# Mixture of experts in 29 tiles of 384 slots in place of 39 tiles of 256

### What is the reference?

```python
logits = einsum('bsd,ed->bse', x, W_router)
gates, indices = top_k(softmax(logits), 2)
gates = gates / sum(gates)
for each expert e:                       # weights is 0 where e was not chosen
    gate = silu(einsum('bsd,fd->bsf', x, W_gate[e]))
    up = einsum('bsd,fd->bsf', x, W_up[e])
    acc += weights[..., e, None] * einsum('bsf,df->bsd', gate * up, W_down[e])
```

### What does the change do?

A tile holds 384 slots in place of 256, and the number of tiles that covers the worst division falls from 39 to 29. A step is one block of the inner width for 384 slots (384 elements) in place of two blocks for 256 (512 elements), so a tile has four steps in place of two; the lag stays three steps. Waits that count steps are rescaled, and the table's comparisons use the new tile size.

```diff
-TILE = 256
+TILE = 384
+BLOCKS = TILE // P
 REGION = B * T
+REGION_TILES = -(-REGION // TILE)
 TILES = (B * T * TOPK + E * (TILE - 1)) // TILE
...
-    STEPS = 2 * TILES
+    STEPS = FT * TILES
     LAG = 3
-    EVAC = LAG + 2
+    EVAC = LAG + FT
...
-        rows = sb("rows", [P, 3, 2, 2, D], F16)
+        rows = sb("rows", [P, 3, BLOCKS, 2, D], F16)
...
-        hid = sb("hid", [P, 2, 512])
-        hid_hi = sb("hid_hi", [P, 4, 512], F16)
-        hid_lo = sb("hid_lo", [P, 4, 512], F16)
-        y = sb("y", [P, 3, 2, D])
+        hid = sb("hid", [P, 2, TILE])
+        hid_hi = sb("hid_hi", [P, 4, TILE], F16)
+        hid_lo = sb("hid_lo", [P, 4, TILE], F16)
+        y = sb("y", [P, 3, BLOCKS, D])
...
             def project(bank, which, t, f):
-                out = bank[:, f % 2 * TILE:(f % 2 + 1) * TILE]
+                out = bank[:, 0:TILE]
...
-                t, s = divmod(n, 2)
-                if s == 0:
+                t, f = divmod(n, FT)
+                if f == 0:
...
-                for f in (2 * s, 2 * s + 1):
-                    last = project(gate_ps[n % 2], 0, t, f)
-                last.then_inc(gate_ready, 1)
+                project(gate_ps[n % 2], 0, t, f).then_inc(gate_ready, 1)
...
-                for f in (2 * s, 2 * s + 1):
-                    w_hi, w_lo = (w_out[:, t % 3, i, f, :] for i in range(2))
-                    for a in range(2):
...
+                w_hi, w_lo = (w_out[:, t % 3, i, f, :] for i in range(2))
+                for a in range(BLOCKS):
...
-                if n >= EVAC and n % 2 == 1:
-                    take_y((n - EVAC) // 2)
+                if n >= EVAC and (n - EVAC) % FT == 0:
+                    take_y((n - EVAC) // FT)
```

More of the change, by code:

```diff
@@ L46 @@
 ONE_ROW = 2 * UG
-ROUTE_CONST = (("expert", E), ("region", E), ("steps", REGION // TILE), ("upto", E * E), ("tile", TILES))
+ROUTE_CONST = (("expert", E), ("region", E), ("steps", REGION_TILES), ("upto", E * E), ("tile", TILES))
 def constants():
@@ L86, in constants @@
     upto = (np.arange(E)[None, :] <= np.arange(E)[:, None]).astype(np.float32)
-    route = {"expert": np.arange(E), "region": np.arange(E) * REGION, "steps": np.arange(REGION // TILE) * TILE, "upto": upto.reshape(-1),
+    route = {"expert": np.arange(E), "region": np.arange(E) * REGION, "steps": np.arange(REGION_TILES) * TILE, "upto": upto.reshape(-1),
              "tile": np.arange(TILES)}
@@ L1298, in dispatch_phase @@
         count = sb("count", [P, E])
-        above = sb("above", [P, E, REGION // TILE])
+        above = sb("above", [P, E, REGION_TILES])
         blocks = sb("blocks", [P, E])
@@ L1499, in table @@
                 link(nc.vector.tensor_tensor(count[:], pos_ps[:, 0:E], c["region"], ALU.subtract))
-                steps = [P, E, REGION // TILE]
+                steps = [P, E, REGION_TILES]
                 link(nc.vector.tensor_tensor(above[:], count[:, :, None].to_broadcast(steps), c["steps"][:, None, :].to_broadcast(steps),
@@ L1569, in experts_phase @@
         w_out = sb("w_out", [P, 3, 2, FT, D], F16)
-        rows = sb("rows", [P, 3, 2, 2, D], F16)
+        rows = sb("rows", [P, 3, BLOCKS, 2, D], F16)
         hT = sb("hT", [P, 2, 2, TILE], F16)
-        th = sb("tanh", [P, 2, 512])
-        half = sb("half", [P, 2, 512])
-        hid = sb("hid", [P, 2, 512])
-        hid_hi = sb("hid_hi", [P, 4, 512], F16)
-        hid_lo = sb("hid_lo", [P, 4, 512], F16)
-        y = sb("y", [P, 3, 2, D])
+        th = sb("tanh", [P, 2, TILE])
+        half = sb("half", [P, 2, TILE])
+        hid = sb("hid", [P, 2, TILE])
+        hid_hi = sb("hid_hi", [P, 4, TILE], F16)
+        hid_lo = sb("hid_lo", [P, 4, TILE], F16)
+        y = sb("y", [P, 3, BLOCKS, D])
         move = sb("move", [P, B * NT * TOPK, E])
@@ L1618, in load_in @@
                 if t >= 3:
-                    sp.wait_ge(up_ready, 2 * (t - 2))
+                    sp.wait_ge(up_ready, FT * (t - 2))
                 sp.dma_start(w_in[:, t % 3].rearrange("p w i f d -> p (w i f d)"),
@@ L1624, in load_out @@
                 if t >= 3:
-                    sp.wait_ge(down_done, 2 * (t - 2))
+                    sp.wait_ge(down_done, FT * (t - 2))
                 sp.dma_start(w_out[:, t % 3].rearrange("p i f d -> p (i f d)"),
@@ L1676, in gate_up @@
                     pe.wait_ge(silu_ready, n - 1)
-                for f in (2 * s, 2 * s + 1):
-                    last = project(gate_ps[n % 2], 0, t, f)
-                last.then_inc(gate_ready, 1)
+                project(gate_ps[n % 2], 0, t, f).then_inc(gate_ready, 1)
                 if n >= 2:
                     pe.wait_ge(hid_ready, n - 1)
-                for f in (2 * s, 2 * s + 1):
-                    last = project(up_ps[n % 2], 1, t, f)
-                last.then_inc(up_ready, 1)
+                project(up_ps[n % 2], 1, t, f).then_inc(up_ready, 1)
             def down(n):
-                t, s = divmod(n, 2)
-                if s == 0:
+                t, f = divmod(n, FT)
+                if f == 0:
                     pe.wait_ge(w_out_loaded[t % 3], 16 * (t // 3 + 1))
@@ L1692, in down @@
                 pe.wait_ge(lo_ready, n + 1)
-                for f in (2 * s, 2 * s + 1):
-                    w_hi, w_lo = (w_out[:, t % 3, i, f, :] for i in range(2))
[L1695 to L1700, removed]
+                w_hi, w_lo = (w_out[:, t % 3, i, f, :] for i in range(2))
+                for a in range(BLOCKS):
+                    slots = slice(a * P, (a + 1) * P)
+                    out = down_ps[t % 2][:, slots]
+                    nc.tensor.matmul(out, hid_lo[:, n % 4, slots], w_hi, start=(f == 0 and a == 0), stop=False, skip_group_check=True)
+                    nc.tensor.matmul(out, hid_hi[:, n % 4, slots], w_lo, start=False, stop=False, skip_group_check=True)
+                    last = nc.tensor.matmul(out, hid_hi[:, n % 4, slots], w_hi, start=False, stop=(f == FT - 1), skip_group_check=True)
                 last.then_inc(down_done, 1)
@@ L1708, in _ @@
                     down(n - LAG)
-                if n % 2 == 0 and n // 2 + 1 < TILES:
-                    turn_rows(n // 2 + 1)
+                if n % FT == 0 and n // FT + 1 < TILES:
+                    turn_rows(n // FT + 1)
         @block.scalar
@@ L1716, in store_hT @@
                 if t >= 2:
-                    act.wait_ge(up_ready, 2 * (t - 1))
+                    act.wait_ge(up_ready, FT * (t - 1))
                 nc.scalar.copy(hT[:, t % 2], turn_ps[:]).then_inc(hT_ready, 1)
@@ L1729, in _ @@
                     act.wait_ge(gate_ready, n + 1)
-                    nc.scalar.activation(th[:, n % 2, :], gate_ps[n % 2][:], ACT.Tanh, scale=0.5 / PROJ_SCALE).then_inc(tanh_ready, 1)
+                    nc.scalar.activation(th[:, n % 2, :], gate_ps[n % 2][:, 0:TILE], ACT.Tanh, scale=0.5 / PROJ_SCALE).then_inc(tanh_ready, 1)
                 if n >= 1:
                     high_part(n - 1)
-                if n % 2 == 0 and n // 2 + 1 < TILES:
-                    store_hT(n // 2 + 1)
+                if n % FT == 0 and n // FT + 1 < TILES:
+                    store_hT(n // FT + 1)
         @block.vector
@@ L1739, in silu_times_up @@
                 dve.wait_ge(tanh_ready, n + 1)
-                nc.vector.scalar_tensor_tensor(half[:, n % 2, :], th[:, n % 2, :], 1.0, gate_ps[n % 2][:], ALU.add,
+                nc.vector.scalar_tensor_tensor(half[:, n % 2, :], th[:, n % 2, :], 1.0, gate_ps[n % 2][:, 0:TILE], ALU.add,
                                                ALU.mult).then_inc(silu_ready, 1)
@@ L1745, in silu_times_up @@
                     dve.wait_ge(lo_ready, n - 1)
-                nc.vector.scalar_tensor_tensor(hid[:, n % 2, :], half[:, n % 2, :], HID_SCALE / PROJ_SCALE ** 2, up_ps[n % 2][:],
+                nc.vector.scalar_tensor_tensor(hid[:, n % 2, :], half[:, n % 2, :], HID_SCALE / PROJ_SCALE ** 2, up_ps[n % 2][:, 0:TILE],
                                                ALU.mult, ALU.mult).then_inc(hid_ready, 1)
             def take_y(t):
-                dve.wait_ge(down_done, 2 * (t + 1))
+                dve.wait_ge(down_done, FT * (t + 1))
                 if t >= 3:
                     dve.wait_ge(y_stored[t % 3], 16 * (t // 3))
-                nc.vector.tensor_copy(y[:, t % 3], down_ps[t % 2][:, 0:TILE].rearrange("p (a d) -> p a d", a=2)).then_inc(y_ready, 1)
+                nc.vector.tensor_copy(y[:, t % 3], down_ps[t % 2][:, 0:TILE].rearrange("p (a d) -> p a d", a=BLOCKS)).then_inc(y_ready, 1)
             def combine(b):
```

### What did one profiled run look like?

The page is one execution under the profiler, slowest core; times in us unless marked ns, Lnnn a source line. Parts: engine busy times, 40 slices in busy tenths (PEclk is TensorE's granted clock), DMA queues, the critical chain, the costliest instruction groups (busy, mean ns, idle before and its releaser), DMA issues. The chain is left out here.

```text
span 1369.1 us, 32649 instructions
## 1 busy us (share of the span) xinstructions
PE 1129.1 (82%) x10271; PEld 640.5 (47%) x10271; DVE 1001.3 (73%) x2442; ACT 772.5 (56%) x1743; POOL 539.7 (39%) x530
## 2 busy tenths in 40 slices
PE   5668989989899995442999982699999899999677
PEld 4124443434444333442999971245455455455233
DVE  3758889898897974773777755678888888877265
ACT  1347777777777873221666640156666566666355
POOL 1123443434434343774555555053353353310122
PEclk8579999999999997555999995599999999999699
DMA  6473334333243421332888851332232232221001
GB/s 229 132 240 95 105 87 127 105 110 104 79 135 105 112 69 38 116 116 94 240 253 248 252 175 31 83 100 74 61 99 79 55 99 76 58 85 37 8 17 46
DMA packets 128623, 149.64 MB, mean 109 GB/s; under 512 B 17847, under 2 KB 101336, under 8 KB 128152
## 3 DMA queue, kind: packets, MB, share of 16 engines
q1 hardware_dynamic: 123836, 139.87, 34.2%
q0 software_dynamic: 4096, 8.40, 2.1%
q10 hardware_dynamic: 610, 0.34, 0.1%
HBM read 92.30 MB, written 55.47 MB: 108 GB/s over the span
## 5 line engine op out<-in xcount | busy, mean ns | idle before, releaser
L1019 DVE TENSOR_REDUCE l_mx<-l_score 128x1 f32<-128x512 f32 (+3 forms) x1024 | 549.0, 582 | 121.5 <-PE l_score L744 67.9
L945 ACT ACTIVATE l_probs<-l_shifted 128x384 f32<-128x384 f32 (+3 forms) x1024 | 446.7, 479 | 234.1 <-PE l_shifted L760 159.7
L741 PE MATMUL l_score<-l_k_stack,l_q_stack 72*128 72x512 bf16 (+3 forms) x1024 | 358.5, 356 | 22.1 <-DMA l_k_stack<-l_parts_dram 11.6
L757 PE MATMUL l_shifted<-l_q_stack,l_k_stack 75*128 75x384 bf16 (+3 forms) x1024 | 334.4, 328 | 36.7 <-ACT l_probs L945 22.9
L1165 POOL TENSOR_TENSOR l_masked<-l_probs,consts 128x512 f32<-128x512 f32 x128 | 139.7, 1092 | 273.7 <-ACT l_probs L945 273.7
L757 PEld LDWEIGHTS l_shifted<-l_q_stack,l_k_stack 75*128 75x128 bf16 x1024 | 99.4, 98 | 233.3 <-ACT l_probs L945 127.0
L775 PE MATMUL l_o<-l_probs,l_v_aug 128*32 128x384 f32 (+3 forms) x1792 | 157.7, 424 | 0.7 <-ACT l_probs L945 0.4
L741 PEld LDWEIGHTS l_score<-l_k_stack,l_q_stack 72*128 72x128 bf16 x1024 | 101.9, 100 | 103.3 <-DVE l_mx L1019 26.9
L1797 POOL TENSOR_TENSOR ex_hid_lo<-ex_hid,ex_hid_hi 128x512 f16<-128x512 f32 x78 | 90.2, 1157 | 88.0 <-ACT ex_hid_hi L1724 88.0
L744 PE MATMUL l_score<-consts_bf 128*128 128x128 bf16 x512 | 115.3, 226 | 0.0
L760 PE MATMUL l_shifted<-consts_bf 128*128 128x128 bf16 x512 | 113.4, 222 | 0.0
(11 more groups left out here) (233 smaller groups left out, 1985.2 us busy)
## 6 DMA issues: line engine op xcount, KB each, us to landing
slots_dram<-zeros SPq DMA_DIRECT2D x32, 640.0 KB, 4.2
ex_w_in<-w_dram SPq DMA_DIRECT2D x39, 512.0 KB, 4.1
l_q_stack<-l_parts_dram SPq DMA_DIRECT2D x192, 96.0 KB
l_k_stack<-l_parts_dram SPq DMA_DIRECT2D x192, 96.0 KB
l_parts_dram<-l_parts SPq DMA_DIRECT2D x32, 384.0 KB, 3.0
ex_w_out<-w_dram SPq DMA_DIRECT2D x39, 256.0 KB, 3.9
w_dram<-ds_w_stage SPq DMA_DIRECT2D x8, 768.0 KB, 3.5
ex_rows<-slots_dram SPq DMA_DIRECT2D x39, 128.0 KB, 3.1
```

The source lines that it names most:

```text
L741: last = nc.tensor.matmul(bank_of_unit[:, 0:cols], q_stack[0:ROWS, h, qt * P:(qt + 1) * P], k_stack[0:ROWS, h, 0:cols], start=True, stop=n ...
L757: last = nc.tensor.matmul(dst[:, lo:T], k_stack[0:SHIFT + 3, h, kt * P:(kt + 1) * P], q_stack[0:SHIFT + 3, h, lo:T], start=True, stop=not ...
L945: nc.scalar.activation(probs[:, kt, i, lo:T], shifted_ps[i % 2][:, lo:T], ACT.Exp).then_inc(exp_done, 1)
L1019: nc.vector.tensor_reduce(mx[:, g % 2, i * NT + qt:i * NT + qt + 1], score_ps[SCORE_BANK[i * NT + qt]][:, 0:cols], AX.X, ALU.max, negate=T ...
```

### What were the times without the change?

| what | us |
|---|---|
| median of 3 runs | 1368.11 (1365.14 to 1369.98) |
| the profiled execution's own time | 1370.92 |
| its span | 1369.1 |
| TensorE busy | 1129.1 |
| VectorE busy | 1001.3 |
| ScalarE busy | 772.5 |
| GpSimd busy | 539.7 |

### What did the forecast say?

TensorE was taken to bound the experts phase: 29 tiles of 6.27 us (182 us) in place of 39 of 4.18 (163 us) add 18.8 us, about 1 us perhaps given back. Likeliest 1386 us, range 1382 to 1391.

### Faster or slower?

Slower: a run takes 0.92% more time than it did.

The changed kernel takes 1381.59 us (median of 12 runs, 1376.31 to 1387.69), the kernel before 1368.78 (12 runs, 1361.71 to 1377.98). The ratio is 1.0092 with a 95% interval of 1.0064 to 1.0119: slower by 12.6 us, between 8.8 and 16.3. The forecast was 1386 us, from 1382 to 1391. The profiled execution took 1378.92 us, its span is 1377.1.

A forecast was written before the change was run, and what follows sets the result against it.

The forecast's parts named there:

- That TensorE bounds the phase, and weight transfers don't: Experts phase: TensorE busy 20.00 of 20 us is the limit; fetching weights 29 times in place of 39 gains nothing.
- That a matmul's pitch goes by its columns: Experts phase, TensorE: 384 columns take 163 ns at the rate of 256 in 108 ns; a tile 6.27 us.
- The rival: Experts phase: pitch set by instruction, 384 columns also 108 ns, tile 4.97 us, kernel 1349 us; faster had chance 0.04.
- That the smaller steps and the shorter lag cost nothing: Experts phase: VectorE about 5.0 us of a 6.27 us tile; lag of 4.7 us still covers a 3.8 us chain.
- That the phase gets 18.8 us longer: Experts phase: padding, 11136 slots in place of 9984, adds 18.8 us, all on the path.
- a shorter last step and a smaller routing table: Experts phase's last step and the routing table: both smaller, together they may give back about 1 us.
- The step that failed is the last one: Whole kernel: the phase's lengthening added to the old time with everything else unchanged, likeliest 1386 us.

### Why the direction and the phase were right and the whole was 4 us too long

**The main cause of the loss of 12.6 us is the padding: 29 x 384 = 11136 slots are worked through in place of 39 x 256 = 9984, and TensorE, which had no idle time in the middle of the experts phase, has more columns to multiply.** With the change a tile went from 4.18 to 6.24 us, and the phase, read from the first transposes of a tile's rows to the first gather of results, from 173.3 to 191.2 us. That it is the slots was shown both ways: with the new shape cut to 26 tiles, 9984 slots, the kernel took 1369.08 us, no more than the kernel before (1368.78), and with the old shape raised to 43 tiles, 11008 slots, it took 1383.36 us, about the changed kernel's 1381.59.

**That TensorE bounds the phase, and weight transfers don't: right.** Between 740 and 760 us it was busy 20.00 of 20 us at the full granted clock in both kernels. The DMA share fell from 0.85 to 0.68 without a gain, as had been said: fewer loads on a resource that nobody waits for were worth nothing here.

**That a matmul's pitch goes by its columns: right.** Forecast were 163 ns for 384 columns, measured 0.49 us for three. The rival, in which every matmul takes the 108 ns that were measured at 256 columns and the kernel comes to 1349 us, is refuted by the same number. The Trainium skill, "TensorE: Matmul & The Clock Gate", section "Back-to-back issue gap", gives two readings: one of columns over 2.4 GHz plus 2.5 ns, called that of a single matmul, and one for streams of weight loads and matmuls, about 81 ns at 128 columns. This trace, in which each matmul has a weight load of its own, agrees with the first (55 to 56 ns at 128, 108 at 256, 163 at 384) and not with the second.

**That the smaller steps and the shorter lag cost nothing: right.** VectorE took 552 to 554 ns for 384 elements against an estimate of 0.56 us, and with the copy of y 5.0 us of a tile of 6.24. Between its first and its last transposes TensorE waits once, 1.7 us for the first weights. GpSimd waits 28.8 us for buffers that the down product holds, and it can afford that: TensorE waits for GpSimd only 1.2 us, behind the last transposes (0.7 before).

**That the phase gets 18.8 us longer, less about 1 us for a shorter last step and a smaller routing table: right in size, in part by luck.** The traces show 17.9, and with the experts phase run three times in the two kernels cut behind it each added pass cost 18.9 us more by medians and 17.7 by traces. But no give-back shows. A tile took 6.24 us where 6.27 had been summed, and 29 x 6.24 - 39 x 4.18 is 17.9 already; the phase exceeds its tiles by 10.3 us before and 10.2 after. The time ahead of the phase, where the table is made, was 1.1 us shorter in the first trace of the changed kernel and 2.1 us longer in the second.

**The step that failed is the last one: the whole kernel was put at the old median plus the phase's lengthening, with everything else unchanged.** The phase got 17.9 us longer and the kernel 12.6, with an interval of 8.8 to 16.3 that leaves 17.9 out. So what surrounds the phase did not stay unchanged: the kernel's median less the phase is 1195.5 us before and 1190.4 after, some 5 us shorter. The size of this is uncertain. When the changed kernel was measured a second time it was 13.9 us slower, with an interval of 9.3 to 20.0. All 51 runs of the kernel before, those taken beside the experiments among them, and all 18 of the changed one have means 14.3 us apart, with a standard error of 0.9, and by them 3.6 of 17.9 us are missing.

What gives it back was not found. It is not a later start, as far as an interval of 13.1 to 22.3 us tells: 17.0 us of pure pause ahead of the gathers made the kernel 17.3 us slower. It isn't simply the shape of 384, since with 26 such tiles the median less the phase is 1198.0 us; yet the time from the first gather to the end does sort by shape, 546.5 to 550.1 us in three traces with tiles of 256 and 541.3 to 545.6 in four with tiles of 384. And it isn't only behind the phase: with both kernels ended behind the experts phase they were 13.1 us apart by medians, while their traces, of one execution each, were 17.8 apart. Where these 4 to 5 us lie and why stays open. A share of it may well be chance, as the same code outside the phase varies by more than that from trace to trace (last section). But over seven measurements, of either kernel with fewer and more tiles and with the pause, the median less the phase falls with the number of slots, from 1198.0 us at 9984 slots to 1189.7 at 12288, and with standard errors of 1 to 2 us chance alone is not the easy answer.

**The range was too narrow as well.** It allowed for 9 us, while single runs of the kernel before spread over 16 (1361.71 to 1377.98), and its base was the median of three of them. The measured 1381.59 us lie 0.4 us under its lower end of 1382, and the second measurement of the changed kernel, 1382.77 us, lies inside: on which side of that end the time fell is chance.

### What carries over to other kernels?

Where an engine is busy without a gap, count its work in slots, padding included: with a fixed number of tiles a larger tile means more padding for the worst division, and here 12% more slots were 10% more time of the phase, whatever the weight loads saved. To tell padding from the shape of a step, give the new shape the old amount of work. And when a gain or loss of 1% is forecast for a long kernel, take the phase from the trace, but leave room for what the untouched phases do between runs; repeating the phase inside a kernel is a way to measure it above that noise.

### What was not expected?

Phases that no one touched differ from trace to trace by up to 9 us: from the first gather to the end seven traces of six kernels show 541.3 to 550.1 us. TensorE's mean granted clock over that time goes with it: 0.91 in the two longest, 0.92 in the four between, 0.93 in the shortest. Here the longest and the shortest, the kernel before and the changed one, in the columns of the earlier trace rows:

```profile
819.00:1369.10 550.10, 464.54 (x3792) 241.79 (x3792) 391.25 (x1006) 289.49 (x656) 187.74 (x185) 0.91 0.22 63
...
835.80:1377.10 541.30, 455.48 (x3792) 238.16 (x3792) 389.07 (x1006) 289.64 (x656) 187.88 (x185) 0.93 0.23 64
```

In the second attention each of the eight batches should take the same time. Here are the starts of the copy of v, one in each batch, on ScalarE in the kernel before, then two stretches at a passage within the batch that starts at 1050.77, and TensorE's pause there:

```profile
1050.77 0.58 ACT L933 COPY l_v_next<-l_proj 128x512 f32<-128x512 f32 x1
...
1103.82 0.58 ACT L933 COPY l_v_next<-l_proj 128x512 f32<-128x512 f32 x1
...
1153.94 0.58 ACT L933 COPY l_v_next<-l_proj 128x512 f32<-128x512 f32 x1
```

```profile
1065.00:1070.00 5.00, 2.83 (x23) 1.22 (x23) 4.55 (x7) 2.24 (x5) 3.21 (x3) 1.00 0.04 13
1070.00:1075.00 5.00, 4.69 (x32) 2.56 (x32) 2.95 (x9) 1.53 (x4) 2.64 (x3) 0.66 0.25 72
...
1070.31 0.76 PE L808 MATMUL l_turn<-consts,l_o_sb 128*128 128x128 f32 x4 [2.20 <-DVE l_shift L1036]
```

One batch takes 53.1 us, the next 50.1. In the long one TensorE is idle for 2.2 of 5 us, and its granted clock then falls to a mean of 0.66 of 2.4 GHz over the next 5 us, so in part of them it was at 1.2. The same passage in the changed kernel:

```profile
1082.00:1087.00 5.00, 4.07 (x44) 2.40 (x44) 4.40 (x11) 2.04 (x7) 4.54 (x4) 1.00 0.16 47
1087.00:1092.00 5.00, 4.18 (x43) 2.29 (x40) 4.34 (x16) 3.83 (x9) 1.27 (x3) 1.00 0.26 74
...
1082.93 0.66 PE L810 MATMUL l_turn<-consts,l_o_sb 128*128 128x128 f32 x4 [1.14 <-DVE l_shift L1038]
```

The pause is 1.1 us there, TensorE kept the full clock, and the batch took 50.2 us (1064.66 to 1114.91). So not all of the 2.9 us between the two batches is the clock: the pause that came first was itself 1.1 us longer. The kernel before has a batch that tells the two apart, from 949.18 to 1000.63 us. Here are its pause at this passage and its row, and the row of the long batch:

```profile
968.66 0.66 PE L808 MATMUL l_turn<-consts,l_o_sb 128*128 128x128 f32 x4 [1.90 <-DVE l_shift L1036]
...
949.18:1000.63 51.45, 47.97 (x439) 26.40 (x438) 42.23 (x108) 30.89 (x75) 23.10 (x22) 1.00 0.30 84
...
1050.77:1103.82 53.05, 49.51 (x439) 26.95 (x438) 42.62 (x108) 30.95 (x76) 23.10 (x22) 0.97 0.27 75
```

With a pause of 1.9 us and the clock full throughout, that batch took 51.5 us; with a pause of 2.2 us and a fallen clock the other took 53.1. Three of six such batches were longer than 51 us in the trace of before (51.3, 51.5 and 53.1), none in that of after. That is 5.2 us of the 8.8 by which the two traces differ behind the phase, and the clock fell in two of the three. Another 3.0 us lie behind the attention's last copy of v: 164.9 us at a mean granted clock of 0.91 before, 161.9 at 0.96 after. What makes the pause long in one batch and short in the next was not looked into.

The Trainium skill says in "TensorE: Matmul & The Clock Gate", section "What's actually happening", that the chip's watch on activity is not tied to the start of a kernel, so the same kernel meets the change of clock at other places from run to run. The traces agree in that the same code is met at either clock; that this is the reason no run here shows.
